# An RWKV block and a quantized feed-forward on eight cores: another order for the first weight loads, for the loads of the gate's tiles, and for two steps of the norms

## The edit

Five things move; no arithmetic is added or taken away.

- GpSimd issues the four receptance tiles (`wr`) first and the eight k/v tiles (`wkv`) behind them; SyncE's stores follow that order. The `wo`, `wfr` and `wfk` tiles keep their places behind those twelve.
- For every block but block 1, SyncE issues the next gate tiles (`wfr`, after the unit of gate product 3) ahead of the loads of the next block's `x`; each load of `x` waits for GpSimd's sum over the old `x`.
- In block 0 the root of the second norm (ScalarE) and its normalization (VectorE, `normal_b`) go tile by tile between the output evictions.
- Block 1's first norm and turn come later in stage 0: the turn at unit 9 and not 6.
- Block 1's eight receptance mixes go from ahead of the k and v products into the loop over the channel groups.

```diff
     if b == 1:
-        return dict(bn=[0, 1, 2, 3], rs=4, z=[4, 4, 5, 5], tr=6,
-                    mix=[6 + n // 2 for n in range(24)],
+        return dict(bn=[1, 2, 3, 4], rs=5, z=[6, 6, 7, 7], tr=9,
+                    mix=[9 + n // 2 for n in range(16)] + [17 + 2 * c for c in range(8)],
...
-                if b < 2:
+                for j in range(TT if b == 0 else int(b == 1)):
                     yield p["nw"]
                     table(EXPT)
-                    act.wait_ge(v_agB, 4 * b + 4)
-                    act.activation(out=rs["B"][:, 0, :], in_=mv["B"][:, :, 1], func=AF.Ln,
+                    u, v = (j, j + 1) if b == 0 else (0, TT)
+                    act.wait_ge(v_agB, 4 * b + v)
+                    act.activation(out=rs["B"][:, 0, u:v], in_=mv["B"][:, u:v, 1], func=AF.Ln,
...
+            def normal_b(b, j):
+                if b < 2:
+                    ve.wait_ge(a_rsB, j + 1 if b == 0 else 5)
+                if j == 0:
+                    if b < 2:
+                        ve.wait_ge(p_trA, 4 * b + 4)
+                    else:
+                        ve.wait_ge(p_trC, 8 if b == 2 else 4 * b)
+                normal("B", j, acc[b % 2][j][:], 0, v_zB)
...
+                    if b == 1:
+                        mix(b, 2, c)
...
                     if hf:
                         gather("B", j, v_agB)
+                    if b == 0 and hf and j:
+                        normal_b(b, j - 1)
...
-            po.dma_start(out=hid[:, 0:2048], in_=wkvd[0]).then_inc(ldH[0], 16)
+            load_f(0, wrd[0])
             po.wait_ge(x_in[TT - 1], 16)
-            for c in range(1, KT):
+            for i in range(1, 4):
+                load_f(i, wrd[i])
+            for c in range(KT):
                 po.dma_start(out=hid[:, 2048 * c:2048 * (c + 1)], in_=wkvd[c]).then_inc(ldH[c], 16)
-            for i in range(4):
-                load_f(i, wrd[i])
             for i in range(2):
                 load_f(4 + i, wod[i])
...
-                for j in range(TT):
-                    yield p["x"]
-                    if b + 1 < NB:
-                        load_x(b + 1, j)
-                for hf in range(2):
+                for i in range(3):
+                    if i == (0 if b == 1 else 1):
+                        for j in range(TT):
+                            yield p["x"]
+                            if b + 1 < NB:
+                                load_x(b + 1, j)
+                        continue
+                    hf = 1 if i == 2 else 0
                     yield p["fr"][4 * hf + 3]
-                    for i in range(2):
-                        n = 16 + 2 * hf + i + NA
+                    for n in range(16 + 2 * hf + NA, 18 + 2 * hf + NA):
                         if n < 20:
                             load_a(b, n)
...
+            for i in range(4):
+                store_f(i, sr_[i], ldF[i], 16)
             for c in range(KT):
                 sp.wait_ge(ldH[c], 16)
                 sp.dma_start(out=skv[c], in_=hid[:, 2048 * c:2048 * (c + 1)]).then_inc(stH[c], 16)
-            for i in range(4):
-                store_f(i, sr_[i], ldF[i], 16)
```

More of the change, by code:

```diff
@@ L650, in attention @@
                 evict_turned(b, "A", G1, B1, 2, p_trA, a_evA)
-                for n in range(16 if b == 2 else 24):
+                for n in range(16 if b in (1, 2) else 24):
                     yield p["mix"][n]
@@ L688, in attention @@
                     gate_tanh(b, c)
-                if b < 2:
+                for j in range(TT if b == 0 else int(b == 1)):
                     yield p["nw"]
                     table(EXPT)
-                    act.wait_ge(v_agB, 4 * b + 4)
-                    act.activation(out=rs["B"][:, 0, :], in_=mv["B"][:, :, 1], func=AF.Ln,
+                    u, v = (j, j + 1) if b == 0 else (0, TT)
+                    act.wait_ge(v_agB, 4 * b + v)
+                    act.activation(out=rs["B"][:, 0, u:v], in_=mv["B"][:, u:v, 1], func=AF.Ln,
                                    bias=e5).then_inc(a_lnB, 1)
-                    act.wait_ge(a_lnB, b + 1)
-                    act.activation(out=rs["B"][:, 0, :], in_=rs["B"][:, 0, :], func=AF.Exp,
+                    act.wait_ge(a_lnB, 4 * b + j + 1)
+                    act.activation(out=rs["B"][:, 0, u:v], in_=rs["B"][:, 0, u:v], func=AF.Exp,
                                    scale=-0.5).then_inc(a_rsB, 1)
@@ L1000, in attention @@
                     ve.wait_ge(v_cy, 3 * b - 1)
-                else:
-                    ve.wait_ge(a_rsB, b + 1)
                 ve.tensor_copy(out=TA[:, :, 1:2], in_=cy[:]).then_inc(v_cy, 1)
-                for j in range(TT):
+                for j in range(TT - 1 if b == 0 else 0, TT):
                     yield p["zb"]
[L1006 to L1011, removed]
+                    normal_b(b, j)
                 yield p["tb"]
```

## The computation

```python
# attention layer ("RWKV"): x is [8, 4096, 1024]
xn = ln(x); xp = shift(xn)                        # shift by one token
k = (xn*mix_k + xp*(1-mix_k)) @ Wk
v = (xn*mix_v + xp*(1-mix_v)) @ Wv
r = sigmoid((xn*mix_r + xp*(1-mix_r)) @ Wr)       # receptance
a = ew*a + exp(k)*v;  b = ew*b + exp(k)           # recurrence over tokens
x = x + (r * a/(b+1e-8)) @ Wo
yn = ln(x); yp = shift(yn)
x = x + sigmoid(yn @ Wfr) * (square(relu((yn+yp)/2 @ Wfk)) @ Wfv)   # Wfr: the gate
x = layernorm(x_in + x)
# second layer: dequantized int weights (groups of 128 rows)
x = layernorm(x + x + 0.5*(silu(ln(x) @ w1 + b1) @ w2 + b2))
```

## Baseline

| | before |
|---|---|
| time, median of 3 runs | 2583.46 us (2583.45 to 2694.46) |
| time of the profiled execution | 2586.78 us |
| its span, slowest core (core 4) | 2585.1 us (all cores: 2553.4 to 2585.1) |
| TensorE busy | 2413.2 us (93%) |
| VectorE, ScalarE, GpSimd busy | 1224.5, 864.0, 204.9 us |
| share of TensorE in the chain that ended last | 84% |
| granted TensorE clock, mean of core 4 | 0.979 |
| TensorE busy in 0 to 20, 20 to 40, 40 to 60, 60 to 80 us | 0.00, 3.48, 1.84, 18.91 us |
| DMA share in 20 to 120 us | 0.97 to 1.03 |
| DMA share in 120 to 140 us | 0.31 |

### One profiled run, no edit

The page is one execution under the profiler, slowest core; times in us unless marked ns, Lnnn a source line. Parts: engine busy times, 40 slices in busy tenths (PEclk is TensorE's granted clock), DMA queues, the critical chain, the costliest instruction groups (busy, mean ns, idle before and its releaser), DMA issues.

```text
span 2585.1 us, 37904 instructions; the slowest of 8 cores (2553.4 to 2585.1 us)
## 1 busy us (share of the span) xinstructions
PE 2413.2 (93%) x11421; PEld 1115.1 (43%) x11648; DVE 1224.5 (47%) x2222; ACT 864.0 (33%) x1403; POOL 204.9 (8%) x168
## 2 busy tenths in 40 slices
PE   1879989889998999989998999989999999999998
PEld 0344444334443444444444444444444444444443
DVE  4677555666432663345632565317542456222203
ACT  3355144241221624134331534206242252413050
POOL 1020210021010001100011001100011000110010
PEclk7989999999999999999999999999999999999999
DMA  9989858999845545464444544445444554445443
GB/s 201 197 190 218 161 159 169 222 192 226 229 157 171 179 139 163 140 197 157 144 151 159 188 147 147 151 146 200 147 139 147 181 181 156 136 146 174 142 141 123
DMA packets 119245, 433.82 MB, mean 168 GB/s; under 512 B 13648, under 2 KB 13648, under 8 KB 119056
## 3 DMA queue, kind: packets, MB, share of 16 engines
q1 hardware_dynamic: 104656, 378.95, 44.7%
q0 software_dynamic: 14400, 52.44, 13.8%
HBM read 422.94 MB, written 60.82 MB: 187 GB/s over the span
## 4 chain that ended last, share of the span: by engine, by line
PE 84%; DMA 6%; DVE 5%; issue 2%; ACT 1%; SPq 1%; POOL 0%; DVEq 0%; ACTq 0%; POOLq 0%
PE ps L495 33%; PE ps L515 30%; PE ps L371 4%; PE ps L454 4%; PE ps L435 4%; PE ps L417 4%; PE ps L410 4%; DMA wA<-s_fr 2%; DMA wF<-wr 2%; PE ps L356 1%; PE ps L544 1%; DMA s_fv<-wF 1%; DMA x<-xcore 1%; DMA wF<-wfv 0%; SPq L1317 0%
## 5 line engine op out<-in xcount | busy, mean ns | idle before, releaser
L515 PE MATMUL ps<-wF,hid 128*128 128x512 bf16 x3998 | 918.1, 381 | 11.5 <-DMA wF<-wfv 4.9
L515 PEld LDWEIGHTS ps<-wF,hid 128*128 128x128 bf16 x4096 | 401.2, 98 | 492.8 <-issue 18.2
L495 PE MATMUL ps<-TC,wF 128*128 128x512 bf16 x2000 | 456.0, 381 | 14.5 <-ACT TB L726 6.5
L495 PE MATMUL ps<-TB,wF 128*128 128x512 bf16 x2000 | 449.6, 380 | 6.5 <-DVE TC L1065 2.6
L495 PEld LDWEIGHTS ps<-TC,wF 128*128 128x128 bf16 x2048 | 200.8, 98 | 254.5 <-issue 20.0
L495 PEld LDWEIGHTS ps<-TB,wF 128*128 128x128 bf16 x2048 | 200.3, 98 | 245.4 <-issue 7.1
L766 ACT ACTIVATE hid<-ps,vec 128x512 bf16<-128x512 f32 x256 | 175.8, 687 | 345.5 <-PE ps L495 343.6
L1077 DVE SCALAR_TENSOR_TENSOR acc<-acc,ps 128x512 f32<-128x512 f32 x64 | 43.7, 687 | 417.7 <-PE ps L515 417.6
L764 ACT ACTIVATE hid<-ps 128x512 bf16<-128x512 f32 x256 | 152.3, 595 | 214.2 <-PE ps L495 214.2
L1225 POOL TENSOR_TENSOR acc<-acc,b2q 128x1024 f32<-128x1024 f32 x32 | 75.5, 2360 | 1466.0 <-ACT acc L735 1466.0
L1129 DVE TENSOR_TENSOR hid<-hid 128x512 bf16<-128x512 bf16 x256 | 108.2, 427 | 112.9 <-ACT hid L764 112.2
(11 more groups left out here) (121 smaller groups left out, 1943.3 us busy)
## 6 DMA issues: line engine op xcount, KB each, us to landing
wF<-s_w SPq DMA_DIRECT2D x224, 512.0 KB, 3.5
wF<-s_fk SPq DMA_DIRECT2D x112, 512.0 KB, 4.1
wF<-s_fv SPq DMA_DIRECT2D x96, 512.0 KB, 3.5
wA<-s_kv SPq DMA_DIRECT2D x56, 512.0 KB, 4.7
x<-xcore SPq DMA_DIRECT2D x32, 512.0 KB, 7.8
wF<-wfv POOLq DMA_DIRECT2D x32, 512.0 KB, 9.2
wF<-q POOLq DMA_DIRECT2D x32, 512.0 KB, 11.2
s_w<-wF SPq DMA_DIRECT2D x32, 512.0 KB, 10.1
```

What stands on the lines that cost most here:

```text
L495: ins = pe.matmul(ps[m % 4][:], tile[:, o:o + 128], src[:, 512 * k:512 * (k + 1)], start=(i == 0), stop=(i == KT - 1))
L515: ins = pe.matmul(ps[j][:], hid[:, 512 * m + 128 * j:512 * m + 128 * (j + 1)], tile[:, 512 * u:512 * (u + 1)], start=(m == 0), stop=(m == 31))
```

## A guess before measuring

TensorE, busy nearly all the time outside three waits, was taken as the bound, so a removed wait should show in the end. 30 + 7 + 3.5, about 41 us, gave 2543 us, range 2527 to 2560.

## Timing with the edit

The kernel now needs 1.5% less time.

The kernel after takes 2542.36 us (median; 2539.81 to 2543.78) where the one before takes 2583.45 us: a ratio of 0.9848, with a 95% interval of 0.9827 to 0.9868. It is 41 us faster; 2543 us was forecast.

What follows compares the result with a forecast made beforehand.

Steps and rivals of the forecast that it cites:

- the gate tiles: Gate product, blocks 2 to 6: issued ahead of the x loads, the fourth gate tile's 31.4 us of waits go, about 30 us.
- the start: Block 0's receptance products and scans: receptance tiles first let scans begin 26 us ahead, but only 7 us is kept.
- block 1's turn: Transposes in stage 0: the 4.28 us wait for normalized tiles goes when the turn comes three steps later, 3 to 4 us.
- they themselves wait for GpSimd: Steady part: the four x loads ahead of the fourth gate tile were said to wait for GpSimd; no separate size.
- the step that matters: Start: TensorE does the first output step before group 2's k product; its tile behind the same twelve loses most of 26 us.
- The third scan: Group 2's scan at the start: moves from 89.84 only to 81 to 84 us, later if the clock has fallen; brings 7 us.
- strongest way to be wrong: Later x loads delay the next block's first norm and stage 0 waits for weight tiles; with both, 2585 to 2590 us.
- three steps later they are ready: Block 1's turn in stage 0: its normalized tiles are ready three steps later, gaining 3 to 4 us.
- Block 0's norm tile by tile: Block 0's second norm, done tile by tile: brings nothing, 0 to 1 us.
- VectorE has no idle time there: Block 0's norm: the reason given for a gain of only 0 to 1 us, no idle time to put it in.

## Review

### Why the prediction was right, and where it was wrong

The forecast was 2543 us, as a sum of 30 us from the gate tiles, 7 us from the start and 3.5 us from block 1's turn; 2542.36 us was measured. Two of the terms were right in kind, the first of them too small, and the third had the wrong sign.

**The main cause: the gate tiles no longer stand behind the loads of x.** In the kernel before, TensorE waited for a gate tile once in each of five blocks, 31.4 us on the slowest core and 17.3 to 23.9 us on the other seven. With this part of the change alone, the kernel before ran 2548.23 us and not 2585.4 us (ratio 0.9858), which is 37 us of the 41, and those waits were zero on every core. Read at one place of the traces, a tile issued behind four loads of x, 2 MB, landed 10.5 us later; ahead of them it took 4.9 to 5.3 us. When the tile was issued ahead of the x loads but only at the unit where they had been issued before, the waits stayed away too (at most 0.9 us on a core, ratio 0.9866): it was what stood ahead of the tile, and not the unit of its issue. The section "Queues, rings and completion order" of "DMA: Bandwidth & Descriptors", a page of the Trainium skill, says that each DMA engine consumes the descriptors of one issuing engine in ring order; these landing times agree.

The prediction said of the x loads that they themselves wait for GpSimd, as part of the cause. The program does have that wait, but the trace doesn't bear it out as a cause: the four were issued together, within 2.93 us, when SyncE reached their unit, and from 600 to 2400 us SyncE shows no wait for GpSimd.

**This term was too small, 30 us for 37 us.** The prediction took the waits alone. The matmuls behind each wait ran at the lower clock: in the kernel before four gate matmuls behind a wait of 6.40 us took 1.86 us, at a granted clock of 0.50 (1.2 GHz), where four ahead of it took 1.03, and the sixteen matmuls behind those took 4.23 us and not 3.62.

```profile
1097.94 1.03 PE L454 MATMUL ps<-wA,TA 128*128 128x512 bf16 x4
1105.37 1.86 PE L454 MATMUL ps<-wA,TA 128*128 128x512 bf16 x4 [6.40 <-DMA wA<-s_fr]
1107.03 4.23 PE L515 MATMUL ps<-wF,hid 128*128 128x512 bf16 x16
...
1118.00 3.62 PE L515 MATMUL ps<-wF,hid 128*128 128x512 bf16 x16
```

Over the run the gate product was busy 115.7 us before and 109.8 after, 5.9 us less on the slowest core for the same matmuls. With the gate order alone, four cores (1, 3, 5 and 7) have complete records on both sides: there the waits that went were 17.9 to 23.9 us, and TensorE was busy 9.8 us less on average (7.8 to 12.7) for the same 11648 matmuls, which makes an estimate of about 2 us for each wait. The prediction also took the waits of one core, the one with the most. On the mean of all eight cores the waits were 21.5 us, and the mean span fell by 31.0 us (2571.2 to 2540.2). So slower matmuls account for most of what the waits leave over; that 31.4 + 5.9 us comes to 37 as well is in part chance, since the time is that of the slowest core, and this is another core from one execution to the next. "TensorE: Matmul & The Clock Gate", a page of the Trainium skill, warns in its section "Why this matters for your kernels" of idle gaps between bursts of matmuls, since the clock goes back to the lower level; this trace agrees, at the five waits of core 4.

**The start: 7 us forecast, 6 us measured for that part alone** (ratio 0.9977, 0.9960 to 0.9994), and stage 0 began 7.0 us earlier. The prediction had the step that matters: with the receptance tiles loaded first the scans would begin about 26 us earlier, and they began 25 us earlier (the first at 54.30 us, 79.17 before), but TensorE came to the first output step and waited 18.8 us there for a tile that still stood behind the same twelve, four for the receptance and eight for k and v. The third scan began at 82.10 us, within the 81 to 84 us that were forecast. With that tile loaded behind the second k/v tile and not behind the eighth, the wait was gone and stage 0 began another 16.2 us earlier. Of that only 11.4 us lasted until the second matrix of stage 0, because TensorE then waited 3.4 to 7.8 us for tiles of the first one. The prediction's strongest way to be wrong, that full DMA engines in stage 0 take the gain back and that the later loads of x hold up the next block's norm, did not come about: after the change TensorE waited at most 1.1 us for a tile of the first matrix, and from 375 us on each core waited 0.4 us in all for a turn. For the earlier output tile the first half of it was right.

**The turn: 3 to 4 us of gain forecast, about 4 us lost.** Block 1's turn, the transposes of its normalized tiles, was moved three steps later in stage 0. The step that failed is "three steps later they are ready", which looked at the normalized tiles alone. They were ready, and the 4.28 us wait was gone. But the sixteen mixes that the k and v products need moved with the turn, while the products stayed where they were. In six of these units ScalarE also copies the split scales: before, eight of the sixteen mixes fell into them and the last mix came at unit 13; after, twelve did and the last came at unit 16, where the products begin. In such a unit two mixes, a Relu and a copy of 1.05 us are 2.9 us of work, where TensorE takes 1.73 us. The first value product of block 1 then waited 6.1 us for the last mix and ran at a granted clock of 0.50, 3.57 us and not 1.89. From the first matmul of stage 0 to the first of its second matrix the eight cores took 88.9 to 91.8 us before and 93.8 to 94.3 after; with the turn put back in the kernel after they took 88.9 to 91.8 again. With the copies moved six units ahead and the later turn kept, they took 87.2 to 89.1 us. The loss is shown in this stretch; the times of whole runs (ratio 0.9836 with the turn put back, 0.9848 after) are too close to tell it.

**Block 0's norm tile by tile: nothing to 1 us forecast, 0.75 us measured.** It was not run alone, but five traces part it from the rest. From the last gate of block 0 to its second turn all eight cores take 17.36 or 17.37 us in the kernel before and in the two kernels that have only the gate order or only the first loads changed. They take 16.61 or 16.62 us in the kernel after and in the one with the turn put back. The reason given, that VectorE has no idle time there, was not right: in the kernel before it was busy 15.8 of the 20 us from 120 to 140 us.

The parts add up: 37 us (gate tiles alone) and 6 us (first loads alone) make 43, and 4 us less for the turn is 39. Measured were 41 us by the medians and 39 by the ratio; the intervals of the first two are 5 and 4 us wide to each side. So the nearness of the sum owes something to luck: 7 us too little for the gate tiles stood against 7 us too much for the turn.

### What to carry to other kernels

Where one engine issues loads for two purposes, read what stands ahead of the load that is needed first: a tile of 512 KB behind 2 MB of data that is needed much later cost a wait in each of five blocks, and exchanging the two was worth 1.4% of the time here. When a load moves up, look for the next instruction of the waiting engine whose data still stands behind the old queue; here it turned 25 us into 7. When work moves to other steps of a pipeline, add up what every engine has to do in those steps, not only whether the inputs are ready.

### What the runs showed that was not expected

- A wait costs more than its length. With the gate order changed alone, TensorE's busy time for the same matmuls fell by 9.8 us on the mean of four cores, besides the waits of 20.1 us: about 2 us for each of the five waits, as an estimate.
- In the kernel before the waits differ much from core to core for the same program, 17.3 us on core 2 and 31.4 us on core 4, and so do the spans, 2553.4 and 2585.1 us; the waits make less than half of that difference. In the profiled execution after the change the spans of all cores lie within 8 us (2531.8 to 2539.8), so the slowest core gained 45.3 us where the mean gained 34.9.
- The granted clock can be neither full nor half: in one execution two cores had 0.81 from 200 to 265 us with TensorE busy throughout, and took 104.0 us for a stretch that the six others did in 88.9 to 90.4 us.
- A turn of 32 transposes took 3.57 us behind a wait of 4.1 us and 1.95 us behind running matmuls.
